# A feature-interaction tower: nine units of samples, the outer two half as large, in place of eight equal pairs

## The diff under test

The samples are cut into nine units: 32, seven times 64, and 32. Buffers keep their size, and a half unit uses half of each; chunk buffers and the DRAM scratch are addressed with the unit's own width, and activations in PSUM keep a tile distance of 512. Unit 0 needs eight gathers, and unit 1's sixteen are issued right behind them. The transpositions of units 1, 2 and 3 move to layer 1 of the unit before (ahead of groups 5, 4 and 1); that of unit 4 to later in layer 2. The first MLP stages move by a unit; the last MLP block takes samples from units 0, 7 and 8. The first two layer-2 products of a unit, each one tile of four shared chunks, become each one tile of two chunks, and the other two chunks a product of their own behind them. GpSimd takes a fifth chunk in the last three units in place of the last two.

```diff
-BS = PAIR // D
+UNITS = (32, 64, 64, 64, 64, 64, 64, 64, 32)
+FJS = tuple(M * n // P for n in UNITS)
...
-            return (2, 3, 8, 9, 11) if p >= NP - 2 else (2, 3, 8, 9)
+            return (2, 3, 8, 9, 11) if p >= NU - 3 else (2, 3, 8, 9)
...
-            return ((0, 2), (4, 2), (6, 2), (10, 1 if p == NP - 2 else 2))
+            return ((14, 2), (0, 2), (4, 2), (6, 2), (10, 1 if p >= NU - 3 else 2))
...
-                    sp.wait_ge(p2_used, NL * (p - 2) + g + 2)
+                    sp.wait_ge(p2_used, NL * (p - 2) + (min(2 * g + 3, NL) if p == 2 else g + 2))
...
             pool.wait_ge(rows_ready, 1)
-            gather(FJ)
-            pool.wait_ge(transposed, 1)
-            gather(4)
-            pool.wait_ge(x0_stored[0], 32)
-            gather(4)
-            pool.wait_ge(rep_in, 16)
-            gather(8)
-            for p in range(NP):
-                more = 4 if p == 0 else 3
+            gather(FJS[0])
+            pool.wait_ge(rows_ready, 2)
+            gather(FJS[1])
+            for p in range(NU):
+                step = {0: 2, 2: 4}.get(p, 3)
...
-                if p + 1 < NP:
+                if 1 <= p < NU - 1:
                     far_products(p + 1)
+                gather(step)
+                if p == 0:
+                    far_products(1)
                 layer2(p)
...
                 sum_z(p, 1)
-                if p + 1 < NP:
-                    sum_z(p + 1, 0)
-                gather(4)
+                if p == 0:
+                    gather(8)
+                sum_z(p + 1, 0)
+                if p:
+                    gather(4)
...
-                    half = x0sh_shared[:, :, TILE * t:TILE * t + TILE]
-                    x2_half = x2_ps[:, TILE * t:TILE * t + TILE].unsqueeze(1).broadcast_to([P, LC, TILE])
+                    w = width(p) // 2
+                    half = x0_chunks(p, NC - LC, GC)[:, :, w * t:w * t + w]
+                    x2_half = x2_ps[:, TILE * t:TILE * t + w].unsqueeze(1).broadcast_to([P, GC, w])
                     nc.vector.tensor_tensor(half, half, x2_half, ALU.mult).then_inc(p2_dve, 1)
...
-                    if p == 0 and g == 1:
-                        transpose_x0(1)
+                    if p < 3 and g == (5, 4, 1)[p]:
+                        transpose_x0(p + 1)
...
-                    if n == 1 and p + 2 < NP:
-                        pe.wait_ge(ring_ready, layer0_turn(p + 1, G0 - 1) + 1)
+                    if 4 <= p + 2 < NU and n == (5 if p == 2 else 1):
                         transpose_x0(p + 2)
```

More of the change, by code:

```diff
@@ L42, in slot_shift, with width, first_gather, mlp_block @@
     return (FIRST_SHIFT + i) % NC
+def width(u):
+    return D * UNITS[u]
+def first_gather(u):
+    return sum(FJS[:u])
+def mlp_block(u):
+    if 1 <= u < len(UNITS) - 2:
+        return (u - 1) // 2, 64 * ((u - 1) % 2)
+    return len(UNITS) // 2 - 1, {0: 0, len(UNITS) - 2: 32, len(UNITS) - 1: 96}[u]
+def mlp_stage(u):
+    return ((u - 1) // 2, (u - 1) % 2) if u else (0, 0)
 def build(nc, fold, row_base, dense_t, ids, table, w0_fwd, w0_bwd, w1, w2, w_top1, b_top1, w_top2, b_top2, w_top3, eye, y):
-    NP = ids.shape[1]
-    NB = NP // 2
+    NU = len(UNITS)
+    NB = sum(UNITS) // P
+    NJ = sum(FJS)
     ND = dense_t.shape[0]
@@ L63, in sem @@
             return ctx.enter_context(nc.semaphore(name))
[L65 to L68, removed]
+        ids_sb = sb("ids_sb", [P, NJ], I32)
+        base_sb = sb("base_sb", [P, FJS[0] + FJ_MAX], I32)
+        rows_sb = sb("rows_sb", [P, NJ], I32)
+        gath = [sb(f"gath{q}", [P, FJ_MAX * D]) for q in range(2)]
         ident = sb("ident", [P, P])
@@ L85, in build @@
         relu_z = [sb(f"relu_z{l}", [P, TILE]) for l in range(NZ)]
-        z = [[sb(f"z{l}_{n}", [P, P]) for n in range(2)] for l in range(NZ)]
+        z = [[sb(f"z{l}_{n}", [P, P]) for n in range(3)] for l in range(NZ)]
         mlp_in_01 = sb("mlp_in_01", [2 * K, P])
@@ L206, in unit @@
                 return 0
-            if p >= NP - 2 and layer:
-                return {(NP - 2, 1): 3 * NP - 5, (NP - 1, 1): 3 * NP - 3, (NP - 2, 2): 3 * NP - 2, (NP - 1, 2): 3 * NP - 1}[p, layer]
+            if p >= NU - 2 and layer:
+                return {(NU - 2, 1): 3 * NU - 5, (NU - 1, 1): 3 * NU - 3, (NU - 2, 2): 3 * NU - 2, (NU - 1, 2): 3 * NU - 1}[p, layer]
             return 3 * p + (-1, 1, 3)[layer]
         def bank(p, layer):
-            if p == NP - 1 and layer == 2:
+            if p == NU - 1 and layer == 2:
                 return x1_ps[:, 0:TILE]
-            if p >= NP - 2 and layer:
-                return acc[layer - 1] if p == NP - 2 and layer == 2 else acc[(NP - 1 - p) % 2]
+            if p >= NU - 2 and layer:
+                return acc[(unit(NU - 2, 1) + (p == NU - 1)) % 2]
             return acc[unit(p, layer) % 2]
@@ L283, in _ @@
                 load_own(1, g)
-            for p in range(NP - 1):
+            for p in range(NU - 1):
                 load_shared(p + 1)
-                if p + 2 < NP:
+                if p + 2 < NU:
                     wait_stored(p + 2)
@@ L295, in _ @@
         def _(pool):
-            ahead = [(p, jj) for p in range(NP) for jj in range(FJ)]
+            ahead = [(p, jj) for p in range(NU) for jj in range(FJS[p])]
             steps = [0]
@@ L313, in sum_z @@
             def sum_z(p, l):
-                r = relu_z[l]
+                r, s = relu_z[l], UNITS[p]
                 pool.wait_ge(acc_read, unit(p, l) + 1)
-                for n in (256, 128):
+                for n in (4 * s, 2 * s):
                     add(r[:, 0:n], r[:, 0:n], r[:, n:2 * n], z_step)
@@ L368, in _, with spread_tile @@
+                sum_z(p + 1, 0)
+                if p:
+                    gather(4)
         @block.scalar
         def _(act):
-            def spread_tile(src, x, t):
+            def spread_tile(p, src, x, t, step):
+                n = width(p) // 2
                 for half in range(2):
-                    last = nc.scalar.activation(x[64 * half:64 * half + 64, TILE * t:TILE * t + TILE],
-                                                src[64 * t:64 * t + 64, :], ACT.Relu)
-                return last
@@ L377, in spread @@
[L377 to L383, removed]
+                    last = nc.scalar.activation(x[64 * half:64 * half + 64, step * t:step * t + n],
+                                                src[64 * t:64 * t + 64, 0:n], ACT.Relu)
+                return last
+            def spread(p, src, x, step, ready):
+                spread_tile(p, src, x, 0, step)
+                spread_tile(p, src, x, 1, step).then_inc(ready, 1)
@@ L472, in _ @@
             act.wait_ge(mlp_in, 8 * 16)
[L473 to L476, removed]
+            for p in range(NU):
+                i, q = mlp_stage(p)
+                if p < 3:
+                    copy_x0(p + 1)
                 if q == 0 and i:
@@ L513, in _, with over, over_tiles, by_tile @@
         def _(dve):
-            x1_bc = x1_ps[:].unsqueeze(1).broadcast_to([P, GC, PAIR])
-            x2_bc = [x2_ps[:].unsqueeze(1).broadcast_to([P, n, PAIR]) for n in (1, 2)]
+            def over(x, p, n):
+                return x[:, 0:width(p)].unsqueeze(1).broadcast_to([P, n, width(p)])
+            def over_tiles(x, p, n):
+                w = width(p) // 2
+                tiles = x[:].rearrange("p (t w) -> p t w", w=TILE)[:, :, 0:w]
+                return tiles.unsqueeze(1).broadcast_to([P, n, 2, w])
+            def by_tile(chunks, p):
+                return chunks.rearrange("p c (t w) -> p c t w", t=2)
             def free_turn(turn):
@@ L530, in layer0 @@
                     free_turn(turn)
-                    nc.vector.tensor_tensor(ring[:, turn % RING, :, :], x0_chunks(q, GC * n, GC),
-                                            aux[:].unsqueeze(1).broadcast_to([P, GC, PAIR]),
+                    nc.vector.tensor_tensor(ring_slot(p, turn), x0_chunks(p, GC * n, GC), over(aux, p, GC),
                                             ALU.mult).then_inc(ring_ready, 1)
@@ L590, in _ @@
             dve.wait_ge(far_in, 16)
-            nc.vector.tensor_tensor(x0far[:, 0, :], x0far[:, 0, :], x0far[:, 1, :], ALU.mult).then_inc(far_dve, 1)
+            n = width(0) // FG
+            nc.vector.tensor_tensor(x0far[:, 0, 0:n], x0far[:, 0, 0:n], x0far[:, 1, 0:n], ALU.mult).then_inc(far_dve, 1)
             dve.wait_ge(far_used, 1)
+            w = width(0) // 2
             for half in range(2):
-                last = nc.vector.tensor_scalar(x1_ps[64 * half:64 * half + 64, TILE:PAIR], bank(0, 0)[64:128, :],
+                last = nc.vector.tensor_scalar(x1_ps[64 * half:64 * half + 64, TILE:TILE + w], bank(0, 0)[64:128, 0:w],
                                                0.0, None, ALU.max)
@@ L597, in _ @@
             dve.wait_ge(x1_b_ready, 1)
-            for p in range(NP):
+            for p in range(NU):
                 layer1(p)
-                if p + 1 < NP:
+                if p + 1 < NU:
                     layer0(p + 1)
```

(45 more changed lines are left out.)

215 lines of the change are left out of this document (117 added, 98 removed).

## The computation

```python
e = stack([tbl_f[ids[:, f]] for f in range(32)], axis=1)      # 512 x 32 x 16
x0 = xk = e
outs = []
for W in (W0, W1, W2):                                         # 32 x h x 64
    xk = relu(einsum('bmd,bhd,mhk->bkd', x0, xk, W))
    outs.append(sum(xk, axis=2))
z = concatenate(outs, axis=1)                                  # 512 x 192
h = concatenate([z, dense_ctx], axis=1)
h = maximum(h @ W_top1 + b_top1, 0.0)
h = maximum(h @ W_top2 + b_top2, 0.0)
y = h @ W_top3
```

## The kernel as it stood

| what | before |
|---|---|
| median of three runs | 362.23 us |
| profiled execution, its own time | 363.27 us |
| its span | 360.9 us |
| TensorE busy | 305.0 us (85%) |
| VectorE busy | 287.0 us (80%) |
| GpSimd busy | 235.4 us (65%) |
| ScalarE busy | 89.1 us (25%) |
| VectorE's wait for the first loaded chunk | 29.3 us |

### One profiled run, no edit

One profiled execution on the slowest core, in us unless ns is written; L12 is line 12 of the kernel. 1 busy time (PEld: TensorE's weight loads), 2 busy tenths in 40 slices (PEclk: granted clock), 3 DMA queues, 4 the chain that ended last, 5 costly groups with the idle time before them and its releaser, 6 DMA issues.

```text
span 360.9 us, 4142 instructions
## 1 busy us (share of the span) xinstructions
PE 305.0 (85%) x1638; PEld 138.0 (38%) x1638; DVE 287.0 (80%) x141; ACT 89.1 (25%) x167; POOL 235.4 (65%) x236
## 2 busy tenths in 40 slices
PE   0029859399997999899989998999899989999990
PEld 0019523033333435344333353434343544432370
DVE  1000599399999999999979999999699999968800
ACT  1001021511108003701180019001620171014020
POOL 4757757897675977897759778977493029306600
PEclk9999969969999999999999999999999999999996
DMA  6407995967990897199507996779259865000000
GB/s 233 108 5 239 411 389 160 395 256 250 403 385 4 317 428 295 20 373 417 233 2 272 165 352 251 257 273 413 100 194 243 308 284 229 4 2 0 0 2 0
DMA packets 21413, 78.25 MB, mean 217 GB/s; under 512 B 10545, under 2 KB 15409, under 8 KB 17170
## 3 DMA queue, kind: packets, MB, share of 16 engines
q1 hardware_dynamic: 10322, 75.35, 55.9%
q10 hardware_dynamic: 6976, 1.58, 2.2%
q0 software_dynamic: 4096, 1.06, 2.0%
HBM read 76.39 MB, written 1.57 MB: 216 GB/s over the span
## 4 chain that ended last, share of the span: by engine, by line
PE 59%; DVE 15%; DMA 11%; issue 6%; POOL 4%; ACT 2%; SPq 1%; ACTq 0%; DVEq 0%
PE acc L614 48%; DMA x0sh_own<-x_scratch 8%; DVE x0sh_shared L555 5%; DVE ring L531 4%; POOL gath L303 4%; DVE ring L545 3%; PE x_ps L614 3%; PE aux L735 2%; DMA x_scratch<-x_t 2%; PE aux L635 1%; DVE x0sh_shared L560 1%; ACT x_ps L373 1%; PE aux L716 1%; PE aux L722 1%; DMA gath<-table,rows_sb 1%
## 5 line engine op out<-in xcount | busy, mean ns | idle before, releaser
L614 PE MATMUL acc<-ring,w_sb 128*64 128x512 f32 x640 | 147.6, 612 | 11.4 <-DVE ring L531 7.4
L303 POOL DMA_INDIRECT gath<-table,rows_sb x128 | 121.3, 948 | 43.4 <-issue 34.6
L333 POOL TENSOR_TENSOR x0sh_own<-x0sh_own,x_sb 128x1024 f32<-128x1024 f32 x34 | 79.5, 2374 | 41.8 <-ACT x_sb L373 41.8
L545 DVE TENSOR_TENSOR ring<-x0sh_own,x_ps 128x2048 f32<-128x2048 f32 x48 | 106.2, 2290 | 0.0
L614 PEld LDWEIGHTS acc<-ring,w_sb 128*64 128x64 f32 x640 | 54.0, 141 | 93.7 <-issue 70.4
L614 PE MATMUL acc<-x0sh_own,w_sb 128*64 128x512 f32 x336 | 74.7, 594 | 0.0
L560 DVE TENSOR_TENSOR x0sh_own<-x0sh_own,x_ps 128x2048 f32<-128x2048 f32 (+1 forms) x30 | 65.6, 2251 | 0.0
L531 DVE TENSOR_TENSOR ring<-x0sh_own,aux 128x2048 f32<-128x2048 f32 x16 | 36.0, 2289 | 35.2 <-DMA x0sh_own<-x_scratch 29.7
L373 ACT ACTIVATE x_ps<-acc 64x512 f32<-64x512 f32 x62 | 35.3, 570 | 78.7 <-PE acc L614 67.2
L614 PEld LDWEIGHTS acc<-x0sh_own,w_sb 128*64 128x64 f32 x336 | 25.5, 137 | 43.7 <-issue 41.5
L545 DVE TENSOR_TENSOR ring<-x0sh_shared,x_ps 128x2048 f32<-128x2048 f32 x16 | 36.0, 2291 | 0.4 <-PE acc L614 0.4
(11 more groups left out here) (51 smaller groups left out, 117.2 us busy)
## 6 DMA issues: line engine op xcount, KB each, us to landing
x0sh_own<-x_scratch SPq DMA_DIRECT2D x23, 2048.0 KB, 15.7
x0sh_shared<-x_scratch SPq DMA_DIRECT2D x8, 2048.0 KB, 7.7
x0rep<-x_scratch SPq DMA_DIRECT2D x8, 512.0 KB, 7.6
gath<-table,rows_sb POOLq DMA_INDIRECT x128
x0sh_own<-x_scratch SPq DMA_DIRECT2D x2, 1024.0 KB, 7.9
w_sb<-w SPq DMA_DIRECT2D x2, 512.0 KB, 5.5
x_scratch<-x_t ACTq DMA_DIRECT2D x8, 128.0 KB, 2.0
x0far<-x_scratch SPq DMA_DIRECT2D x8, 128.0 KB, 8.2
```

The lines of the kernel that those rows point to most:

```text
L303: pool.indirect_dma_start(out=gath[p % 2][:, D * jj:D * jj + D], out_offset=None, in_=table, in_offset=bass.IndirectOffsetOnAxis(ap=rows_s ...
L333: nc.gpsimd.tensor_tensor(chunk, chunk, x2_sb[:], ALU.mult).then_inc(p2_pool, 1)
L545: nc.vector.tensor_tensor(ring[:, turn % RING, :, :], x0_chunks(q, GC * g, GC), x1_bc, ALU.mult).then_inc(ring_ready, 1)
L614: last = nc.tensor.matmul(to[64 * t:64 * t + 64, :], w, prod[:, TILE * t:TILE * t + TILE], start=start, stop=stop)
```

## Forecast, written ahead of the run

VectorE was taken to bound the kernel after the fill. 362.2 - 12.5 (fill) + 14 (one more full unit +35.2, final half unit saving some 21) - 3 (split) gave about 361 us, 353 to 368 in 8 of 10 cases.

## On the chip

Slower: a run takes 2.1% more time than it did.

The changed kernel takes 372.09 us (median of four runs, 370.39 to 376.24) where the kernel before takes 363.39 us in the same comparison: 1.0211 times as long, 95% interval [1.0165, 1.0256]. It is slower, clear of the noise. The profiled execution took 372.85 us, its span is 371.1 us, against 363.27 us and 360.9 us before.

The account below looks back on a forecast made before the run.

Parts of the forecast that it names:

- VectorE is the limit in the middle: After the fill: sixteen products of 2290 ns per pair of 64 samples bound the kernel, 35.2 us from pair to pair.
- half units cost little more than half: Products of a half unit: sixteen at 1218 ns, so two half units cost only about 1 us more than one pair.
- The times of the fill: Start of the kernel: first products of unit 1 near 55, unit 2 near 90, unit 3 near 127.5 us.
- The step that failed: the end: Last units: one more full unit adds 35.2 us, the final half unit saves some 21, together +14 us.
- A smaller miss: the front: Fill up to unit 3's first product: near 127.5 against 140.1 us before, a gain of 12.5 us.
- The prediction's way to slower: Gathers of units 2 and 3 fall behind GpSimd's other work, each waits some 4 us more: 368 us.
- The split: First layer-2 products of a unit: smaller ones let TensorE start sooner and take back some 3 us of waits.

## Afterwards

### Why the prediction was wrong

The forecast was 361 us, a small gain, and the kernel takes 372.09 us, 1.0211 times the kernel before.

**The main cause.** The change takes no product away, so it can win only by having less idle time at the front and at the end, and it had more at both. At the front VectorE waits 11.5, 8.2 and 4.8 us for the rows of units 1, 2 and 3, 24.5 us in all, where the kernel before waited 5.5 us ahead of pair 1 and not ahead of pairs 2 and 3. At the end the half unit's few matmuls do not cover the time in which ScalarE reads the accumulators of the whole unit before, and TensorE pauses for 3.29 us. Half a period of the steady middle (35.2 us from one whole unit's first product to the next) is 17.6 us. The front, with half a unit less to do, should have brought unit 3's first product forward by as much and gave 9.5, so 8.1 us were lost there; the last stretch should have shrunk by as much and shrank by 13.5, so 4.1 were lost there; 1.9 us were gained between. Together they are the 10.2 us by which the span grew. Each loss was taken back by an edit that removes no work. With only the order of gathers, copies and transpositions of units 2 and 3 changed, unit 3's first product came 8.4 us earlier (121.98 against 130.42) and the time was 364.0 us, level with the kernel before (1.0004). With only the first MLP layer's matmuls moved into TensorE's pause, the last stretch took 55.2 us in place of 60.0 and the time was 367.2 us (1.012). With both it was 356.61 us (0.9829), the last stretch 55.8 us.

**What held.** That VectorE is the limit in the middle, and that half units cost little more than half: half products take 1216 ns against 2278 ns. In a row, where they overlap a little, six half ones take 6.88 us and six whole ones 13.27, which makes two half units 1.3 us dearer than a whole one, near the forecast of about 1. The times of the fill came near for units 1 and 2: unit 1's first product was forecast near 55 and came at 53.19, unit 2's near 90 and came at 90.31. For unit 1 that is in part luck: its transposition came 2.4 us later than forecast (40.40 for 38), and the way from there was 4.2 us shorter than the 17.0 that had been counted. The way from transposition to first product stayed long beside the half unit's work that is to cover it: it was 17.0 us for pair 1 before (52.59 to 69.64), and is 12.8 us for unit 1 now (40.40 to 53.19), 15.0 for unit 2 (75.31 to 90.31) and 16.3 for unit 3 (114.09 to 130.42).

**The step that failed: the end.** The prediction said that a final half unit saves some 21 us, "half of its own products, and of what the tail does after 325.82". From the last unit's first product to the end of the span the kernel before took 73.5 us, the changed one 60.0: 13.5 us saved, 7.5 us less than forecast. Two things are in that. VectorE's own products in this stretch, to its last layer-2 product, fall by 16.2 us (from 287.37 to 338.1 less 4.25 of waits before, from 311.09 to 349.9 less 8.46 of waits after), and what follows them by 1.6: 17.8 us, some 3 less than the 21. And VectorE's waits in the stretch, for whose growth the sum had no term, grew by 4.2 us. 4.72 us of the waits after (3.21 and 1.51) are for TensorE, which sets this end: it pauses 3.29 us until an accumulator has been read, its next sixteen matmuls take 5.35 us, and behind them it goes on without a pause that the timeline shows to 350.76 and the last products, with the layer 2 of a whole unit and two MLP layers in it that no half unit shortens. Filling the pause took the work from the same matmuls to the last products from 34.8 to 31.0 us. With both half units put at the end and the fill left alone, the kernel took 368.35 us against 361.69 for eight pairs with the split; in the two profiled executions, 8.3 us apart, 6.4 us of that lie behind the first product of the unit with index 6, which shows the loss at the end by itself. The pause at the end is for the most part the half unit's: in the eight pairs with the split TensorE paused 0.73 us at that place, and though the same move made them faster too, from 361.69 to 358.38 us, their last stretch shrank by only 0.9 us; most of their gain lay in the middle.

**A smaller miss: the front.** 12.5 us were to be left at unit 3, its first product near 127.5; 9.5 were, with the product at 130.42. With the 16 to 17 us that the prediction counts from a transposition to the first product, the transposition was to come near 111 us, and it came at 114.09: it stands behind the first group of unit 2's layer 1, which TensorE began only at 112.37, though VectorE's products for unit 1's layer 2 ended at 108.04. The prediction's way to slower was that each of units 2 and 3 waits 4 us more for late gathers, 368 us. Gathers were not what the transpositions waited for at last: unit 2's last gather was issued at 66.4 and its transposition came at 75.31, unit 3's at 107.5 and 114.09; in both cases their place in TensorE's order came last. How much of the 8 us that the new order of units 2 and 3 gained came from the gathers moved ahead and how much from the transpositions was not taken apart, since the one needs the other.

**The split.** Cutting the first layer-2 products smaller was to take back 3 us. In the eight pairs alone it gave 0.6% (361.69 us, 0.9943 [0.9908, 0.9979]), and with it undone the changed kernel took 376.64 us (1.031 [1.0236, 1.0385]), so it is not what made the kernel slower. The stretch between unit 3 and the last unit grew by 33.3 us, where 35.2 less 3 had been forecast, so this term was 1 us off. The three misses, 7.5, 3.0 and 1.1 us, are the difference, to 0.1 us, between the forecast's -1.3 us (-12.5 + 35.2 - 21 - 3) and a span that grew by 10.2.

**What it was not.** Not TensorE's clock in the fill: with 55 and 35 matmuls without use in TensorE's waits ahead of units 1 and 2 the granted clock from 53 to 62 us rose from 0.70 to 1.00, and the time stayed (373.21 us, 1.027 [1.0222, 1.0318]). Not loads that crowd each other: with the rows of units 2 and 3 fetched early, issuing the first chunk group by itself left unit 1's first product where it was (53.65 against 53.58 us) and the time too (364.43 against 364.0 us).

**What stays open.** The longest wait, ahead of unit 1, was 13.64 us with the new order of units 2 and 3 and 12.82 with the MLP layer moved as well; nothing tried here shortened it. With the MLP layer moved on top of the new order, unit 3's first product came 3.3 us earlier than without the move (118.68 against 121.98), though nothing ahead of it was changed; why is not known, and so the move's own worth is nearer to the 3.6 us of the last stretch than to the 7.4 us between the two times. Whether the nine units are better than eight pairs when both are mended (356.61 and 358.38 us, with intervals that overlap) is not settled.

### What to carry to other kernels

A smaller first piece brings the first product forward, but it also brings less work to hide the next piece's way through gather, transposition, store and reload; follow the first product of each later piece in the timeline until it is back in the steady rhythm, and order the feeding engine's work for those pieces first. Work out the end from the engine that sets it there, not from the one that limits the middle: halving the last piece shortens only that piece's own work, and what other pieces and stages have put into the same stretch stays. An engine's pause at a fixed point of its order is a place for work that is ready, and it can be worth more than the pause.

### What the runs showed of the hardware

Sixteen matmuls behind a pause of 3.29 us took 5.35 us, and behind one of 1.31 us 3.65 us. The granted clock tells the two apart, in stretches of the changed kernel and of the run with the MLP layer moved (start:end length, busy us of PE, PEld, DVE, ACT, POOL, granted clock, DMA share, GB/s):

```profile
320.00:325.00 5.00, 4.98 (x16) 1.61 (x18) 5.00 (x4) 1.80 (x5) 5.00 (x3) 0.66 0.01 3
```

```profile
314.00:319.00 5.00, 4.81 (x24) 1.67 (x26) 5.00 (x4) 2.44 (x7) 5.00 (x3) 1.00 0.00 0
```

A mean of 0.66 is a mix of the two levels, 1.2 and 2.4 GHz; 1.00 is 2.4 GHz throughout. So the pause of 3.29 us cost 1.70 us more than its length. In the fill a like drop (0.70 from 53 to 62 us) cost nothing that was measured: with matmuls without use in the waits it was 1.00 there, and the time was 373.21 us against 372.09.

At 2.4 GHz half-width matmuls cost half: the chain of the changed kernel has 32 matmuls of 256 columns in 3.45 us (at 346.84), 108 ns each, and 16 of 512 columns in 3.43 us (at 304.03), 214 ns each. The Trainium skill, "TensorE: Matmul & The Clock Gate", section "Wait — 56ns, not 53.3ns?", gives columns divided by 2.4 GHz and about 2.5 ns more, 109 ns and 216 ns by an estimate from it; the trace agrees to 2 ns.

Issuing later loads behind an earlier one on the same queue did not slow the earlier one: unit 1's first product stood at 53.58 us with them and at 53.65 us when they were held back until the earlier one had landed. The Trainium skill, "DMA: Bandwidth & Descriptors", section "Queues, rings and completion order", says that each DMA engine takes descriptors in the order of its ring; what was measured here agrees with that.
